# Expert layers of one block: where GpSimd makes low parts, where rows stay whole float32, and how one-hot tables are spread

## The chip, the cores and the metric

The kernel runs on one core of one Trainium2 chip. The metric is the device time of one execution in microseconds (us), and the median of several executions is compared. Engines are named as in the profile: PE is TensorE (PEld its weight loads), DVE is VectorE, ACT is ScalarE, POOL is GpSimd, SP is SyncE, which issues most DMAs.

## The reference

The block is a feed-forward layer, an attention layer and the same feed-forward layer again, on 4096 rows of 128 values. The feed-forward layer is what the change touches:

```python
xn = xf * rsqrt(mean(xf * xf) + eps);  probs = softmax(xn @ router_w.T)
topk_p, topk_i = top_k(probs, 2);      rw = topk_p / sum(topk_p)
dispatch = argsort(~sel, stable)[:, :capacity]          # capacity 640 rows for each of 8 experts
xg = xf[dispatch]
eout = (silu(xg @ rg) * (xg @ ru)) @ rd                 # per expert, inner width 512
routed = zeros.at[dispatch].add(eout * (w * valid))
shared = silu(x @ sg) * (x @ su) @ sd                   # every row, inner width 1024
x = x + 0.5 * (shared + routed)
```

## The kernel before

Each feed-forward layer is one program of 128 units, in 16 sections of 8. Units 0 to 47 are six chunks of 512 rows through the shared weights, units 48 to 111 the eight experts, units 112 to 127 the last two chunks. A unit n is one slice of 128 inner values: PE computes gate and up (`gate_up`, L950: six matmuls, each product as hi*hi + lo*hi + hi*lo of fp32r parts), ACT the silu (L516), DVE the product `h` (`hidden`, L786), and PE multiplies it by the down weights (`down`) three units later. PE's loop issues gate_up(n), odd jobs, down(n-3). Two pairs of PSUM banks take turns, so gate_up(n) waits for hidden(n-2). All waits are semaphores, and each engine runs its own instructions in the order written.

For `down` a unit is either *split* (list `SPLIT`): ACT makes the high part of `h` (L523), POOL (units in `LOW_POOL`, L406) or DVE (units in `LOW_DVE`, L793) the low part, and PE does three fp32r matmuls (L985); or *whole* (tuple `WHOLE`): one float32 matmul straight from `h` (L977), no parts. Before, units 0 to 7 are whole, POOL makes the low parts of units 8 to 36, DVE those of 37 to 127.

Routing runs on DVE in steps 19 to 37, behind the `hidden` of the step (`route(n)`): softmax, two best experts (units 21 to 24), weights, slots, digits of the slots, then one-hot tables `row1`, `fields` and `col1` in bfloat16 (L727 to L734). PE counts rows per expert in iteration 26 (L910) and turns the tables into row lists in four parts (L920) in iterations LIST-3 to LIST (33 to 36). DVE makes the indices after that (L738 to L748), and POOL then issues, one after another, 30 gathers of rows (L415), the low parts of expert 2's gate and up weights (`split_low`, L424 and L425), stores of results (L440) and so on. Expert 2 is first used by unit 64, whose gate_up waits for those low parts.

At the end, POOL has stored the last results; SP reads the routed rows back, two halves per chunk (L362, eight chunks); POOL adds the two halves (`sum_back`, L430) and DVE adds the sum to `x` (`add_routed`, L817), chunk 0 in step 121 to chunk 7 in step 128. In the first layer DVE also measures the rows (L824). After unit 127 ACT keeps the last down result, PE turns it (L1006) and DVE adds it (`receive`, L802).

Step or iteration n below is the pass of an engine's loop that has gate_up(n), silu(n) or hidden(n).

Of the kernel before, what the change touches and what calls it, by code (L numbers as in the profile page):

```python
# [24 lines left out]
P = 128  # L25
# [21 lines left out]
assert SEG == 2 * RT  # L47
BEFORE = 6
RUN = 8
UNITS = (CHUNKS + NE) * SEG  # L50
AHEAD = 3
SPLITS = 4
# [1 line left out]
ROW = DIM + NE  # L54
XR = 3
SECTIONS = [(c, None) for c in range(BEFORE)] + [(None, e) for e in range(NE)] + [(c, None) for c in range(BEFORE, CHUNKS)]
WHOLE = tuple(range(SEG))
SPLIT = [n for n in range(UNITS) if n not in WHOLE]
ROUTE = 19
LIST = ROUTE + 17  # L60
LOW_POOL = [n for n in SPLIT if n < LIST + 1]
LOW_DVE = [n for n in SPLIT if n not in LOW_POOL]
FIRST = SEG + 2
EARLY_T = 8
# [78 lines left out]
def build(nc, x_in, consts, table, w_qkv, w_proj, gain, router_t, rg, ru, rd, sg, su, sd, out):  # L143
    with ExitStack() as ctx:
# [3 lines left out]
        def sem(name):  # L148
# [40 lines left out]
            "ident_loaded", "few_loaded", "rest_loaded", "table_loaded", "router_loaded", "sg_loaded", "su_loaded", "sd_loaded",  # L189
            "router_high", "router_low", "sd_high", "sd_split", "first_high", "first_low", "shared_high", "shared_low",  # L190
            "tern_steps", "tern_made", "tern_turned", "tern_kept",
            "consts_b", "zero_set", "zeroed", "wd_stored", "r_summed", "r_added", "out_stored",
        )}
        s_back = [sem(f"routed_rows_back_{c}") for c in range(CHUNKS)]
        s_rows = [sem(f"routed_rows_stored_{u}") for u in range(2)]
# [24 lines left out]
        def ffn(f):  # L220
            with ExitStack() as tmp:
# [82 lines left out]
                with nc.Block() as block:  # L304
# [68 lines left out]
                    def _(pool):  # L373
# [50 lines left out]
                            pool.tensor_tensor(lo[:, 0, :], raw[:, 0, :], hi[:, 0, :], ALU.subtract)  # L424
                            pool.tensor_tensor(lo[:, 1, :], raw[:, 1, :], hi[:, 1, :], ALU.subtract).then_inc(S["w_low_gu"], 1)  # L425

                        def sum_back(c):

                            pool.wait_ge(s_back[c], 32 * (f + 1))
                            pool.tensor_tensor(back[c][:, 0], back[c][:, 0], back[c][:, 1], ALU.add).then_inc(S["r_summed"], 1)  # L430

                        def put_rows(e):

                            pool.wait_ge(S["eo_made"], E0 + e + 1)
# [27 lines left out]
                        split_low(7)  # L462
                        for e in range(4, NE):
                            put_rows(e)
                        for c in range(CHUNKS):
                            sum_back(c)
                        pool_at[0] = mine.at + mine.k

                    @block.scalar
# [118 lines left out]
                    def _(dve):  # L588
# [84 lines left out]
                        def pick(k):  # L673

                            mine.link(dve.tensor_reduce(sm[:, 2, :], key, AX, ALU.max))
                            mine.link(dve.tensor_tensor(oh[:, k, :, :], bcast(sm[:, 2, :], NE), ekey, ALU.is_equal))

                        def route(n):

                            if n == ROUTE:  # L680
# [36 lines left out]
                            elif n == ROUTE + 10:  # L717
# [4 lines left out]
                                dve.wait_ge(S["table_loaded"], 16 * (f + 1))  # L722
                                if f == 0:
                                    dve.wait_ge(S["consts_b"], 2)
                            elif n in (ROUTE + 11, ROUTE + 12):
                                k = n - ROUTE - 11
                                mine.link(dve.tensor_tensor(by_run(row1[:, k, :, :]), count_b[:, 0:NJ], by_run(bcast_at(digits[:, 1, k, :], 1, NJ)),  # L727
                                                            ALU.is_equal))
                                dve.tensor_scalar(fields[:, k, 0, :, :], row1[:, k, :, :], cst[:, C_PART:C_PART + 1], None, ALU.mult)
                                dve.tensor_tensor(fields[:, k, 1, :, :], row1[:, k, :, :], bcast_at(tile_b[:, k, :], 1, NJ), ALU.mult)\  # L730
                                   .then_inc(S["rows_made"], 1)
                            elif n in (ROUTE + 13, ROUTE + 14):
                                k = n - ROUTE - 13
                                dve.tensor_tensor(by_run(col1[:, k, :, :]), count_b, by_run(bcast_at(digits[:, 0, k, :], 1, P)), ALU.is_equal)\  # L734
                                   .then_inc(S["cols_made"], 1)
                            elif n == LIST + 1:
                                dve.wait_ge(S["listing"], f + 1)
                                mine.link(dve.tensor_copy(lists, ps[:, 7, 0:2 * NJ].rearrange("p (a j) -> p a j", a=2)))  # L738
                                mine.done(dve.tensor_scalar(ids[:, 2, :], lists[:, 1, :], float(TILES), float(ROWS), ALU.is_gt, ALU.mult))
                                mine.link(dve.scalar_tensor_tensor(out=ids[:, 0, :], in0=lists[:, 1, :], scalar=float(P),  # L740
                                                                   in1=lists[:, 0, :], op0=ALU.mult, op1=ALU.add))
                                mine.link(dve.scalar_tensor_tensor(out=ids[:, 1, :], in0=ids[:, 0, :], scalar=-float(P), in1=ids[:, 2, :],
                                                                   op0=ALU.add, op1=ALU.subtract))
                                dve.tensor_scalar(gidx[:], ids[:, 1, :], 0.0, None, ALU.max).then_inc(S["listed"], 1)
                                mine.link(dve.tensor_scalar(ids[:, 2, :], lists[:, 1, :], 0.0, FAR, ALU.is_equal, ALU.mult))
                                mine.link(dve.scalar_tensor_tensor(out=ids[:, 1, :], in0=ids[:, 0, :], scalar=-float(P), in1=ids[:, 2, :],
                                                                   op0=ALU.add, op1=ALU.add))
                                dve.tensor_scalar(sidx[:], ids[:, 1, :], 0.0, None, ALU.max).then_inc(S["lists_kept"], 1)  # L748
# [61 lines left out]

                        def add_routed(c):

                            dve.wait_ge(S["r_summed"], C0 + c + 1)
                            xc = x[:, TPB * c:TPB * (c + 1), :]
                            if c < CHUNKS - 1:
                                dve.wait_ge(S["x_added"], C0 + c + 1)
                            dve.tensor_tensor(xc, xc, back[c][:, 0], ALU.add).then_inc(S["r_added"], 1)  # L817

                        def remeasure(c):

# [781 lines left out]
```

## Time and profile before

| | |
|---|---|
| median of 3 runs | 1070.05 us (1067.91 to 1070.26) |
| profiled execution, time | 1069.62 us |
| profiled execution, span | 1067.8 us |
| first layer, attention, second layer | 0 to 312, 312 to 764, 764 to 1067.8 us |

The span is the time from the first to the last instruction in the profile; the time of that execution is 1.8 us more. Starts are counted from the span's start. A matmul's row shows its whole latency (0.39 us for 512 columns), while the next one starts 0.23 us later, so a PE period is read from start to start. "idle before" is how long the engine had nothing running ahead of the row, with what ended it.

### The profile page before, as it was taken

The page shows a single profiled execution, that of the slowest core. Times are in us where ns is not written, and L with a number is a line of the kernel's source. Part 1 is how long each engine was busy: PE and PEld are TensorE (multiplying, and loading weights), DVE is VectorE, ACT ScalarE, POOL GpSimd, SP SyncE. Part 2 cuts the span into 40 slices and gives each one's busy share as a digit, 9 for nine tenths or more (in the row PEclk, how much of TensorE's full clock was granted, in tenths as well). Part 3 has the DMA queues.
Part 4 walks back from the last instruction along what each step waited for, and adds up shares of the span by engine and source line. Part 5 has one row for each costly group of instructions (what it writes and reads, how often), then busy time and mean ns, then how long its engine had stood idle before and what let it go on. Part 6 is the DMA issues. An engine that isn't in the chain of part 4 may idle for free. (4 is left out here: it accounts for less than half of the span.)

```text
span 1067.8 us, 18775 instructions
## 1 busy us (share of the span) xinstructions
PE 936.2 (88%) x6691; PEld 685.4 (64%) x6691; DVE 740.8 (69%) x1425; ACT 614.1 (58%) x1023; POOL 472.2 (44%) x436
## 2 busy tenths in 40 slices
PE   3998899999943769999989999999699889999996
PEld 2676689998732435555555555554366668889984
DVE  5548677886786887777777887683244693788766
ACT  3555246776523447867666867757455533667653
POOL 2384457767522105161515241000136543776854
PEclk9999899999965699999999999999889999999998
DMA  8151112331500000000000000000033320223117
GB/s 239 40 177 28 45 30 50 95 91 45 158 15 0 1 2 2 2 1 3 2 4 2 2 2 1 3 1 2 11 99 94 104 64 11 54 78 108 41 61 211
DMA packets 79902, 52.85 MB, mean 49 GB/s; under 512 B 13376, under 2 KB 72640, under 8 KB 79808
## 3 DMA queue, kind: packets, MB, share of 16 engines
q1 hardware_dynamic: 73216, 39.68, 12.9%
q0 software_dynamic: 5120, 10.82, 3.7%
q10 hardware_dynamic: 1472, 1.12, 0.4%
q8 instruction: 56, 0.92, 0.4%
q14 instruction: 38, 0.31, 0.1%
HBM read 31.28 MB, written 20.19 MB: 48 GB/s over the span
## 5 line engine op out<-in xcount | busy, mean ns | idle before, releaser
L1408 DVE TENSOR_REDUCE a_negm<-ps 128x1 bf16<-128x384 f32 (+3 forms) x352 | 217.8, 640 | 65.9 <-PE ps L1502 63.4
L516 ACT ACTIVATE silu<-ps 128x512 f32<-128x512 f32 (+1 forms) x256 | 132.8, 519 | 219.1 <-PE ps L950 218.5
L786 DVE TENSOR_TENSOR h<-ps,silu 128x512 f32<-128x512 f32 (+1 forms) x256 | 150.5, 588 | 153.2 <-ACT silu L516 150.4
L1313 ACT ACTIVATE a_pm<-ps 128x1024 f32<-128x1024 f32 x160 | 164.1, 1028 | 77.0 <-PE ps L1523 75.3
L1500 PE MATMUL ps<-a_kt,a_qt 128*128 128x384 bf16 (+3 forms) x512 | 138.2, 313 | 17.5 <-DVE a_negm L1408 15.5
L523 ACT CAST h_hi<-h 128x320 fp32r<-128x320 f32 (+1 forms) x240 | 126.7, 528 | 28.1 <-DVE h L786 28.1
L1521 PE MATMUL ps<-a_qt,a_kt 128*128 128x384 bf16 (+3 forms) x512 | 116.4, 302 | 8.2 <-DMA a_qt<-a_nmt 3.9
L406 POOL TENSOR_TENSOR h_lo<-h,h_hi 128x512 fp32r<-128x512 f32 x58 | 78.5, 1355 | 98.2 <-ACT h_hi L523 98.1
L793 DVE TENSOR_TENSOR h_lo<-h,h_hi 128x320 fp32r<-128x320 f32 (+1 forms) x182 | 115.8, 636 | 0.0
L1500 PEld LDWEIGHTS ps<-a_kt,a_qt 128*128 128x128 bf16 x512 | 51.3, 101 | 95.4 <-DVE a_negm L1408 65.2
L1502 PE MATMUL ps<-mask_qk,ident_b 128*128 128x128 bf16 x512 | 101.1, 226 | 0.0
L440 POOL DMA_INDIRECT routed_rows<-second,sidx x80 | 82.6, 1032 | 34.8 <-issue 22.3
L1537 PE MATMUL ps<-a_pm,a_v 128*32 128x512 f32 (+3 forms) x1024 | 95.5, 444 | 1.1 <-ACT a_yt L1301 1.1
L415 POOL DMA_INDIRECT first<-xn_rows,gidx x80 | 82.9, 1037 | 26.1 <-issue 23.0
L1523 PE MATMUL ps<-mask_kq,ident_b 128*128 128x128 bf16 x512 | 93.5, 220 | 0.0
L950 PE MATMUL ps<-xt_hi,sg_hi 128*128 128x512 f32 x128 | 62.5, 488 | 20.9 <-DVE h L786 14.5
L950 PE MATMUL ps<-xgthi,whi 128*128 128x320 f32 x256 | 80.4, 314 | 0.0
L950 PE MATMUL ps<-xgtlo,whi 128*128 128x320 f32 x256 | 79.0, 309 | 0.0
L950 PE MATMUL ps<-xgthi,wlo 128*128 128x320 f32 x256 | 78.8, 308 | 0.0
L1521 PEld LDWEIGHTS ps<-a_qt,a_kt 128*128 128x128 bf16 x512 | 50.3, 98 | 41.5 <-issue 9.6
L1236 POOL TENSOR_TENSOR a_kn<-a_rc,a_r 128x128 bf16<-128x128 f32 x16 | 6.5, 430 | 141.1 <-DVE a_r L1402 141.1
L1226 POOL TENSOR_TENSOR a_ms<-a_ms,neg_half 128x80 f32<-128x80 f32 x5 | 65.8, 13152 | 2.4 <-DVE a_ms L1358 2.4
(239 smaller groups left out, 2132.1 us busy)
## 6 DMA issues: line engine op xcount, KB each, us to landing
routed_rows<-zero SPq DMA_DIRECT2D x16, 512.0 KB, 5.7
first<-routed_rows SPq DMA_DIRECT2D x20, 256.0 KB, 5.1
xn_rows<-xn SPq DMA_DIRECT2D x16, 256.0 KB, 2.4
wraw<-rg SPq DMA_DIRECT2D x16, 256.0 KB, 3.0
wraw<-ru SPq DMA_DIRECT2D x16, 256.0 KB, 3.6
wraw<-rd SPq DMA_DIRECT2D x16, 256.0 KB, 4.0
wraw<-routed_rows SPq DMA_DIRECT2D x12, 256.0 KB, 4.5
x<-x_in SPq DMA_DIRECT2D x4, 512.0 KB, 9.7
```

The lines of the kernel that those rows point to most:

```text
L516: act.activation(s_[:, n % 2, 0:width(n)], ps[:, 2 * (n % 2), 0:width(n)], ACT.Silu).then_inc(S["silu_made"], 1)
L523: act.copy(hs[0][:, at % SPLITS, 0:width(n)], h_[:, n % SPLITS, 0:width(n)]).then_inc(S["h_hi"], 1)
L786: dve.tensor_tensor(h_[:, n % SPLITS, 0:w], ps[:, 2 * (n % 2) + 1, 0:w], s_[:, n % 2, 0:w], ALU.mult)\
L793: dve.tensor_tensor(hs[1][:, q, 0:w], h_[:, r, 0:w], hs[0][:, q, 0:w], ALU.subtract).then_inc(S["lo_by_dve"], 1)
L950: mm = pe.matmul(ps[:, 2 * (n % 2) + bank, 0:width(n)], w[a], rhs[b], start=(j == 0), stop=(j == len(parts) - 1))
L1313: act.activation(pm[j % 2][:, c, :], ps[:, bank:bank + 2, :].rearrange("p b c -> p (b c)"), ACT.Exp, scale=SC).then_inc(A["exp_made"], 1)
L1408: dve.tensor_reduce(negm[:, t, h:h + w], src, AX, ALU.max, negate=True).then_inc(A["m_reduced"], 1)
L1500: pe.matmul(bank[:, i * keys:(i + 1) * keys], qt[p][:, head // 2, t * P:(t + 1) * P], kt[p][:, 2 * j + head % 2, 0:keys], start=True, stop ...
L1502: mm = pe.matmul(bank[:, (i + 1) * keys - P:(i + 1) * keys], ident_b[:], mask_qk[:], start=False, stop=True)
L1521: pe.matmul(out_, kt[p][:, 2 * j + r % 2, k * P:(k + 1) * P], qt[p][:, 2 * j + r // 2, k * P:SEQ], start=True, stop=False)
L1523: mm = pe.matmul(out_[:, 0:P], ident_b[:], mask_kq[:], start=False, stop=True)
L1537: mm = pe.matmul(ps[32 * r:32 * r + 32, BO, k * P:SEQ], v1[p][:, k, j, :], pm[j % 2][:, c, o:o + SEQ - k * P], start=(i == 0), stop=(i == ...
```

## The change

`WHOLE` also takes in units 19 to 38 (the 20 of routing) and the last 8 units (120 to 127). `LOW_POOL` shrinks to units 8 to 18; `LOW_DVE` is then units 39 to 119. LIST moves from 36 to 38. The row tables keep their six operations and the column tables are cut in halves, and both are spread over steps 30 to 36 instead of 30 to 33. `sum_back` goes away, and `add_routed` waits for the DMA itself and adds both halves.

```diff
+ROUTE = 19
+LIST = ROUTE + 19
...
-WHOLE = tuple(range(SEG))
+WHOLE = (*range(SEG), *range(ROUTE, LIST + 1), *range(UNITS - SEG, UNITS))
 SPLIT = [n for n in range(UNITS) if n not in WHOLE]
-ROUTE = 19
-LIST = ROUTE + 17
-LOW_POOL = [n for n in SPLIT if n < LIST + 1]
+LOW_POOL = [n for n in SPLIT if n < ROUTE]
 LOW_DVE = [n for n in SPLIT if n not in LOW_POOL]
...
-                        def sum_back(c):
-
-                            pool.wait_ge(s_back[c], 32 * (f + 1))
-                            pool.tensor_tensor(back[c][:, 0], back[c][:, 0], back[c][:, 1], ALU.add).then_inc(S["r_summed"], 1)
-
...
-                        for c in range(CHUNKS):
-                            sum_back(c)
...
+                            elif n == ROUTE + 11:
+                                rows(0)
+                                tile_numbers(0)
+                            elif n == ROUTE + 12:
+                                slot_numbers(0)
+                                rows(1)
+                            elif n == ROUTE + 13:
+                                tile_numbers(1)
+                                slot_numbers(1)
+                            elif n in (ROUTE + 14, ROUTE + 15, ROUTE + 16, ROUTE + 17):
+                                k, h = divmod(n - ROUTE - 14, 2)
+                                part = slice(h * P // 2, (h + 1) * P // 2)
+                                last = dve.tensor_tensor(by_run(col1[:, k, part, :]), count_b[:, part], by_run(bcast_at(digits[:, 0, k, :], 1, P // 2)),
+                                                         ALU.is_equal)
+                                if h == 1:
+                                    last.then_inc(S["cols_made"], 1)
...
-                            dve.wait_ge(S["r_summed"], C0 + c + 1)
+                            dve.wait_ge(s_back[c], 32 * (f + 1))
                             xc = x[:, TPB * c:TPB * (c + 1), :]
                             if c < CHUNKS - 1:
                                 dve.wait_ge(S["x_added"], C0 + c + 1)
-                            dve.tensor_tensor(xc, xc, back[c][:, 0], ALU.add).then_inc(S["r_added"], 1)
+                            mine.link(dve.tensor_tensor(xc, xc, back[c][:, 0], ALU.add))
+                            dve.tensor_tensor(xc, xc, back[c][:, 1], ALU.add).then_inc(S["r_added"], 1)
```

POOL's instructions of a layer, from the last first weights to the first gathers; `h_lo` is the low part of `h`, x is how many stand in a row:

```order
 L398 CAST whi_0<-wraw 128x512
 L400 TENSOR_TENSOR wlo_0<-wraw,whi_0 128x512
-L406 TENSOR_TENSOR h_lo<-h,h_hi 128x512 x21
+L406 TENSOR_TENSOR h_lo<-h,h_hi 128x512 x3
 L415 DMA first<-xn_rows,gidx 128x136 x30
 L424 TENSOR_TENSOR wlo_0<-wraw,whi_0 128x512
```

Eighteen low parts are gone from this place, and nothing takes their place ahead of the gathers.

DVE before, steps 30 to 34, where the tables are made (`h` is `hidden`, tables lie in `first` and `second`):

```order
L727 TENSOR_TENSOR first<-count,second 128x1280
L729 TENSOR_SCALAR second<-first,cst 128x1280
L730 TENSOR_TENSOR second<-first,tile_b 128x1280
L786 TENSOR_TENSOR h<-ps,silu 128x512
L727 TENSOR_TENSOR first<-count,second 128x1280
L729 TENSOR_SCALAR second<-first,cst 128x1280
L730 TENSOR_TENSOR second<-first,tile_b 128x1280
L786 TENSOR_TENSOR h<-ps,silu 128x512
L734 TENSOR_TENSOR first<-count,second 128x4096
L786 TENSOR_TENSOR h<-ps,silu 128x512
L734 TENSOR_TENSOR first<-count,second 128x4096
```

and with the change, steps 30 to 35 (two more such steps follow):

```order
L673 TENSOR_TENSOR first<-count,second 128x1280
L678 TENSOR_TENSOR second<-first,tile_b 128x1280
L798 TENSOR_TENSOR h<-ps,silu 128x512
L682 TENSOR_SCALAR second<-first,cst 128x1280
L673 TENSOR_TENSOR first<-count,second 128x1280
L798 TENSOR_TENSOR h<-ps,silu 128x512
L678 TENSOR_TENSOR second<-first,tile_b 128x1280
L682 TENSOR_SCALAR second<-first,cst 128x1280
L798 TENSOR_TENSOR h<-ps,silu 128x512
L744 TENSOR_TENSOR first<-count,second 128x2048
L798 TENSOR_TENSOR h<-ps,silu 128x512
L744 TENSOR_TENSOR first<-count,second 128x2048
```

At most two table operations now stand between two `hidden`, and a column table comes in two halves.

DVE in steps 121 to 123 of the second layer, before:

```order
L786 TENSOR_TENSOR h<-ps,silu 128x512
L793 TENSOR_TENSOR h_lo<-h,h_hi 128x512
L817 TENSOR_TENSOR x<-x,first 128x512
L786 TENSOR_TENSOR h<-ps,silu 128x512
L793 TENSOR_TENSOR h_lo<-h,h_hi 128x512
L817 TENSOR_TENSOR x<-x,first 128x512
```

and with the change:

```order
L798 TENSOR_TENSOR h<-ps,silu 128x512
L829 TENSOR_TENSOR x<-x,first 128x512
L830 TENSOR_TENSOR x<-x,first 128x512
L798 TENSOR_TENSOR h<-ps,silu 128x512
L829 TENSOR_TENSOR x<-x,first 128x512
L830 TENSOR_TENSOR x<-x,first 128x512
```

The low part of a step is replaced by a second addition of the same size.

## Rows read from the trace of the kernel before

**Rows 1.** The page's part 1: busy time, share of the span and instructions.

```profile
PE 936.2 (88%) x6691; PEld 685.4 (64%) x6691; DVE 740.8 (69%) x1425; ACT 614.1 (58%) x1023; POOL 472.2 (44%) x436
```

**Rows 2.** Windows, units 22 to 41: from:to, sum; busy PE PEld DVE ACT POOL; PEclk; DMA share; GB/s.

```profile
82.70:148.40 65.70, 57.78 (x286) 45.81 (x285) 47.25 (x70) 25.75 (x46) 29.12 (x22) 0.95 0.13 33
```

**Rows 3.** Timeline of PE, routing of layer 1: start, duration, work, [idle before, releaser].

```profile
97.73 1.94 PE L910 MATMUL ps<-second,ones_b 128*128 128x248 bf16 x31
...
101.00 0.60 PE L1006 MATMUL ps<-cst,dt 128*128 128x128 f32 x4
...
120.09 2.60 PE L920 MATMUL ps<-second,first 128*128 128x80 bf16 x16 [3.56 <-DVE first L734]
...
137.77 0.50 PE L950 MATMUL ps<-xt_hi,sg_hi 128*128 128x512 f32 x1
...
146.28 0.39 PE L950 MATMUL ps<-xt_hi,sg_hi 128*128 128x512 f32 x1
...
148.38 0.39 PE L950 MATMUL ps<-xt_hi,sg_hi 128*128 128x512 f32 x1
```

**Rows 4.** Timeline of PE, a whole unit's down and the next matmul.

```profile
40.72 1.02 PE L977 MATMUL ps<-h,sd_f 128*128 128x512 f32 x2
41.81 0.39 PE L950 MATMUL ps<-xt_lo,sg_hi 128*128 128x512 f32 x1
```

**Rows 5.** Timeline of DVE, routing of layer 1.

```profile
92.57 0.42 DVE L670 TENSOR_TENSOR xn<-xn,second 128x256 f32<-128x256 f32 x1
93.03 1.49 DVE L671 TENSOR_TENSOR xn<-xn,cst 128x256 f32<-128x256 f32 x1
94.55 0.69 DVE L786 TENSOR_TENSOR h<-ps,silu 128x512 f32<-128x512 f32 x1
...
114.04 0.81 DVE L727 TENSOR_TENSOR first<-count,second 128x1280 bf16<-128x1280 bf16 x1
...
117.76 2.27 DVE L734 TENSOR_TENSOR first<-count,second 128x4096 bf16<-128x4096 bf16 x1
...
140.98 1.00 DVE L739 TENSOR_SCALAR xn<-xn 128x40 f32<-128x40 f32 x1
```

**Rows 6.** Timeline of POOL, layer 1: a low part, the first gather, expert 2's low parts.

```profile
92.94 1.29 POOL L406 TENSOR_TENSOR h_lo<-h,h_hi 128x512 fp32r<-128x512 f32 x1 [1.74 <-ACT h_hi L523]
...
143.45 1.25 POOL L415 DMA_INDIRECT first<-xn_rows,gidx  x1 [1.51 <-DVE gidx L744]
...
183.07 1.30 POOL L424 TENSOR_TENSOR wlo<-wraw,whi 128x512 fp32r<-128x512 f32 x1
```

**Rows 7.** Timeline of PE, layer 1: unit 64, the first of expert 2.

```profile
188.04 0.39 PE L950 MATMUL ps<-xgthi,whi 128*128 128x320 f32 x1
```

**Rows 8.** Tail of layer 2: PE, DVE, POOL, SP's queue; last, page part 6.

```profile
1042.05 0.39 PE L950 MATMUL ps<-xt_hi,sg_hi 128*128 128x512 f32 x1
...
1061.91 0.63 PE L985 MATMUL ps<-h_hi,sd_lo 128*128 128x512 f32 x1
...
1064.37 0.69 DVE L802 SCALAR_TENSOR_TENSOR x<-ps,x 128x512 f32<-128x512 f32 x1 [2.93 <-PE ps L1006]
...
1051.47 1.78 DVE L817 TENSOR_TENSOR x<-x,first 128x512 f32<-128x512 f32 x1
...
1051.05 5.03 POOL L430 TENSOR_TENSOR wraw<-wraw 128x512 f32<-128x512 f32 x3
...
1044.68 5.57 SPq L362 DMA_DIRECT2D wraw<-routed_rows  x6
...
wraw<-routed_rows SPq DMA_DIRECT2D x12, 256.0 KB, 4.5
```

**Rows 9.** Timelines of the tail of layer 1.

```profile
286.01 4.91 POOL L430 TENSOR_TENSOR first<-first 128x512 f32<-128x512 f32 x3 [1.33 <-DMA first<-routed_rows]
...
288.41 0.86 DVE L824 BATCH_NORM_STATS2 st<-x 128x6 f32<-128x128 f32 x4
...
309.49 0.69 DVE L802 SCALAR_TENSOR_TENSOR x<-ps,x 128x512 f32<-128x512 f32 x1 [2.86 <-PE ps L1006]
```

More of the change, by code:

```diff
@@ L191, in build @@
             "tern_steps", "tern_made", "tern_turned", "tern_kept",
-            "consts_b", "zero_set", "zeroed", "wd_stored", "r_summed", "r_added", "out_stored",
+            "consts_b", "zero_set", "zeroed", "wd_stored", "r_added", "out_stored",
         )}
@@ L676, in pick, with rows, tile_numbers, slot_numbers @@
                             mine.link(dve.tensor_tensor(oh[:, k, :, :], bcast(sm[:, 2, :], NE), ekey, ALU.is_equal))
+                        def rows(k):
+                            mine.link(dve.tensor_tensor(by_run(row1[:, k, :, :]), count_b[:, 0:NJ], by_run(bcast_at(digits[:, 1, k, :], 1, NJ)),
+                                                        ALU.is_equal))
+                        def tile_numbers(k):
+                            dve.tensor_tensor(fields[:, k, 1, :, :], row1[:, k, :, :], bcast_at(tile_b[:, k, :], 1, NJ), ALU.mult)
+                        def slot_numbers(k):
+                            dve.tensor_scalar(fields[:, k, 0, :, :], row1[:, k, :, :], cst[:, C_PART:C_PART + 1], None, ALU.mult)\
+                               .then_inc(S["rows_made"], 1)
                         def route(n):
@@ L724, in route @@
                                     dve.wait_ge(S["consts_b"], 2)
[L725 to L735, printed above, removed]
+                            elif n == ROUTE + 11:
[14 more added lines that the diff above has]
+                                    last.then_inc(S["cols_made"], 1)
                             elif n == LIST + 1:
```

## Prediction

> **What bounds the kernel now.** I read the busy shares first: PE is busy 88% of the span, DVE 69% [rows 1]. So a stretch is PE's unless its timeline shows PE waiting; attention, which the diff doesn't touch, lies between the two layers. In a stretch where PE is fed, two units start 2.10 us apart, and that is nine split matmuls of 0.233 us [rows 3]. Two places of each layer are worse than this.
>
> The first is routing. The window of units 22 to 41 is 65.70 us long and PE is busy 57.78 of it; the granted clock averages 0.95, so part of it ran at the lower of PE's two levels, 1.2 instead of 2.4 GHz [rows 2]. PE's own work at full clock is 20 units of 2.10 (42.0), the counts (1.9), two transposes (0.5 each) and four list parts of 2.33 each (the next unit's start less the part's: 137.77 - 135.44), 9.3 [rows 3]; with 0.5 for some five matmuls that follow another kind of work (0.50 us instead of 0.39) that is 54.7. So 11 us per layer are lost: 7.9 of idle time, the rest mostly clock. DVE is what comes late. One of its operations on 128x256 takes 0.42 us, the next 1.49 [rows 5]; the slow one ends at 94.52, 0.29 after POOL's low part that began at 92.94 and took 1.29 [rows 6]. Both read SBUF, and DVE gets its result only when POOL has finished. And the list part at 120.09 waited 3.56 us for a column table [rows 3].
>
> The second is the tail, where POOL's sums do the same: DVE's add at 1051.47 takes 1.78 us instead of 0.69 while POOL sums for 5.03 us on end [rows 8]. From unit 123, at 1042.05, to the last down at 1061.91 there are 19.9 us; at 2.10 a unit and 0.70 a down it would be about 13.
>
> **The change, part by part.** *Whole downs.* A whole down starts at 40.72; 41.81 is the second matmul of the gate_up behind it [rows 4]. Less the slot of the first, 0.23, the down occupies PE for 0.86 us. A split one is three of 0.233, 0.70. So 28 more whole units per layer cost 0.16 each where PE is the bound, 56 x 0.16 = 9.0 us over both layers, which the gains below must exceed. They take PE's inputs one step earlier (from `h`, not from parts), so no wait is added, and ACT loses one cast and POOL or DVE one subtraction per unit, none of which is on the path.
>
> The Trainium skill, page "FP8 and Floating Point Precision", section "TensorE Precision Notes", has true float32 at four passes against one. By four slots of 0.233 an estimate is 0.93 a down, 0.23 more than split, 12.9 us for the 56 and a result 3.9 later than mine. The row's 0.86 is what the sum goes by.
>
> *Routing.* POOL has nothing between the low part of unit 18 and the gathers, so DVE's operations there should take their short times: two tables of at most 0.81 and a `hidden` of 0.69 are 2.3 us in steps 30 to 32, a half column table (half of 2.27) and `hidden` are 1.8 in steps 33 to 36 [rows 5]. A PE period is now 2.10 + 0.16 = 2.26, and PE has a unit of slack, the two pairs of banks; the column tables end a step or more ahead of the list parts that need them. So the stretch should run at PE's pace: 54.7 + 20 x 0.16 + 0.3 for one stall where ACT changes its function table, about 58.3. Unit 42 then starts 7.3 us earlier than 148.38. Later cover: the attention constants that DVE makes between `hidden` in layer 1 also move two steps, and hide in the same slack; if that cover went, each would cost its overhang over 2.26 only.
>
> *The lists.* They are ready two units later. The first gather started 143.45 - 137.77 = 5.68 us after unit 37 started [rows 3, 6]; of that, an index operation took 1.00 us for 40 columns [rows 5], which I price at 0.3 when POOL is idle. After: about 5.0 after unit 39. Unit 39 starts three periods ahead of unit 42 (141.1 - 6.8 = 134.3), so the first gather starts at 139.2, 4.3 earlier. From first gather to `split_low` took 39.6 us, 30 of about 1.3 us on POOL alone [rows 6], and the two low parts end 2.6 after 183.07, at 185.7; after, 181.4. Unit 64 started at 188.04 [rows 7]; with 7.3 saved it would start at 180.7, so it waits for the low parts until 181.4, and the layer is 6.65 ahead, not 7.3. Behind that POOL's queue is 4.3 ahead and PE 6.65, so 2.3 us of POOL's slack in the experts are used up; I take it that they are there, since its work per expert is unchanged (the rival below is the other case). For layer 2, the same program, I take the same 6.65.
>
> *The tail of layer 2.* POOL is out of it. DVE's step is `hidden` and two adds, at most 3 x 0.69 = 2.1 us, under 2.26 [rows 8]. The added wait is DVE's for the DMA, in order; behind it is the next `hidden`, for which silu has done its part, and behind that PE's next but one unit. SP issues the last of the reads at 1044.68 + 5.57, its landing 4.5 later at about 1054.1 [rows 8]; the eighth add stands in step 128, after the last `hidden`, and the others come at one per 1.5 to 1.8 us, ahead of PE's 2.26. So PE sets the pace: from unit 123's start 1.40 for its gate_up, 0.43 for transposes and 0.86 (2.69), four units of 2.26 and three downs of 0.86 end at 1042.05 + 14.3 = 1056.4; before, 1061.91 + 0.43 = 1062.3. That is 6.0 less; the last transposes, which ran at the lower clock in the rows before, could bring up to 0.5 more. I take 6.2.
>
> *The tail of layer 1.* Here DVE also measures the rows (0.86 for four, 0.78 start to start), and two adds (1.32), this and `hidden` (0.60) are 2.70 us, above 2.26: DVE is the bound. Chunk 1's halves land at about 286.0, where POOL began to sum them [rows 9]. From there: 2.10, `hidden` and one `receive` 1.20, 2.10, four steps of 2.70, one add of 1.32: 17.5, so the last `receive` starts at 303.5 instead of 309.49 [rows 9]: 6.0 less.
>
> **Sum.** 2 x 6.65 + 6.0 + 6.2 = 25.5. The profiled execution took 1069.62, so the changed one should take 1044.1; the median of the runs is 0.43 above the profiled one: 1044.5. Both terms of each layer already hold the 0.16 per whole down.
>
> **Rivals.** *The forecast* (1040 to 1048 with the errors of its own terms): 62%.
>
> *POOL's queue sets the pace after routing.* The gathers are only 4.3 ahead, each about 1.3 us on POOL; if unit 64 and what follows it (results put back, the next low parts) tie the experts to POOL's queue, each layer gains 4.3 to 4.5 there, not 6.65: 1069.6 - 2 x 4.4 - 12.2, about 1049. For it: unit 64 already waits 0.7 by my sum. Against it: between the low parts and unit 64 there were 2.4 us of slack before. The low parts also block DVE's subtractions of the experts. In the Trainium skill, page "SBUF — State Buffer", section "Who interferes with whom", an instruction of DVE with two SBUF inputs and one of GpSimd exclude each other for the whole of an instruction. The 1.49 us in rows 5 agrees with that, and by it the block moves with the low parts rather than going away. 15%.
>
> *DVE waits in order for the reads.* If the landing of a chunk comes after its step's `hidden`, the wait holds the next `hidden` and so PE. For it: the reads land 1.5 to 1.8 us apart, only somewhat faster than the units. If half of the tails' gain goes, 1069.6 - 13.3 - 6, about 1050.5. 11%.
>
> *More than forecast*: the full 7.3 in both layers, full clock in the tails: 1038 to 1041. 6%.
>
> *The change doesn't do what it says*: DVE's long operations are not due to POOL, so routing stays where it is. The lists are then two units (4.2) and 0.16 x 20 later, some 4 per layer more, and the tails give 12 at most: 1069.6 + 8 - 12, about 1066. 3%.
>
> *Slower*: a whole down costs more where gate_up and down alternate than in rows 4, for example by a drain on either side. The point where it decides is (25.5 + 9.0) / 56 = 0.62 us of excess per whole down, that is 1.31 us instead of 0.86. At twice the row, 1.72, the 56 cost 57 instead of 9, and the result is 1069.6 - 34.5 + 57, about 1092. Against it: rows 4 stand between gate matmuls just as the new ones do. 3%.
>
> **How the numbers follow.** The likeliest case gives 1044.5. What tells a change from none is about 0.2%, 2 us. The range takes in the forecast's own spread downward (the 0.5 of clock in each tail, the 0.65 per layer of waiting that may not occur, and 2 for the stall prices), 1040, and upward both rivals of partial gain, 1052; it leaves out parts of the last three, about 1 in 10, and of the tails. Faster 0.94, within 0.2% 0.02, slower 0.04.
>
> **What would show it.** Periods of 2.26 between units 22 and 42 without idle time ended by DVE, and a granted clock near 1.0 there; a whole down of 0.86; unit 42 at about 141.1, the first gather at 139.2, unit 64 at 181.4; the last `receive` of layer 1 at about 296.8 (303.5 less the 6.65 before it), and in the last tail PE ending its downs 14.3 after unit 123 starts. I am wrong if DVE's operations stay long with POOL idle, if a whole down takes over 1 us, or if unit 64 waits longer on POOL than 1 us.

## The result, and the profile after

| | before | changed |
|---|---|---|
| median | 1070.15 us (1067.91 to 1070.47, 4 runs) | 1053.89 us (1053.29 to 1055.93, 4 runs) |
| profiled execution, time | 1069.62 us | 1053.29 us |
| profiled execution, span | 1067.8 us | 1051.5 us |

The ratio is 0.9856, 95% interval [0.9837, 0.9875]: 13.4 to 17.4 us less. The forecast was 25.5 less, 1044.5, with a range of 1040 to 1052. The direction was right, the size was not.

The two profiled executions differ by 16.3 us of span, and where PE starts the same unit in both tells where they come from. "Ahead" is the start before less the start after.

| stretch | forecast | measured |
|---|---|---|
| start to unit 20, layer 1 | 0 | -0.3 |
| layer 1, units 20 to 42 | 7.3 | 8.2 |
| layer 1, units 20 to 120 (holds the line above) | 6.65 | 2.65 |
| tail of layer 1, to its last `receive` | 6.0 | 5.8 |
| attention and layer 2 to unit 20 | 0 | -2.5 |
| layer 2, units 20 to 42 | 7.3 | 8.3 |
| layer 2, units 20 to 120 (holds the line above) | 6.65 | 4.2 |
| tail of layer 2 | 6.2 | 6.4 |
| sum, without the two lines held in others | 25.5 | 16.3 |

Routing and both tails did what the forecast says. What is missing lies behind routing, in the experts (6.4 us over both layers), and in attention (2.5), which no edit touches.

The page's part 1 of the changed kernel, which answers to [rows 1]:

```profile
PE 931.6 (89%) x6583; PEld 678.2 (64%) x6635; DVE 715.1 (68%) x1425; ACT 583.8 (56%) x967; POOL 398.9 (38%) x384
```

The windows view of units 22 to 41 of layer 1, as in [rows 2], and of the first units of expert 2 in layer 1 and in layer 2:

```profile
82.98:140.41 57.43, 57.43 (x265) 41.80 (x264) 35.09 (x68) 14.87 (x25) 1.30 (x2) 1.00 0.14 34
183.30:187.20 3.90, 3.83 (x16) 3.83 (x17) 1.27 (x3) 0.79 (x2) 3.12 (x4) 0.56 0.69 213
933.80:938.00 4.20, 4.18 (x18) 4.18 (x19) 1.25 (x4) 1.30 (x4) 3.15 (x4) 0.61 0.62 219
```

The first line is a stretch in which PE never waits, at a granted clock of 1.00; before it was 65.70 us with 57.78 busy at 0.95. The other two show a granted clock of 0.56 and 0.61, so PE ran mostly at the lower of its two levels there, and the timeline of PE shows what came ahead of it:

```profile
138.16 0.79 PE L963 MATMUL ps<-xt_hi,sg_hi 128*128 128x512 f32 x1
...
183.37 0.41 PE L963 MATMUL ps<-xgthi,whi 128*128 128x320 f32 x1 [3.78 <-POOL wlo L425]
...
184.26 0.47 PE L963 MATMUL ps<-xgtlo,whi 128*128 128x320 f32 x1
...
188.09 0.31 PE L963 MATMUL ps<-xgthi,whi 128*128 128x320 f32 x1
...
192.77 0.41 PE L998 MATMUL ps<-h_hi,whi 128*128 128x320 f32 x1 [0.48 <-DVE h_lo L805]
...
933.82 0.41 PE L963 MATMUL ps<-xgthi,whi 128*128 128x320 f32 x1 [3.16 <-POOL wlo L425]
```

138.16 is unit 41; unit 42 follows at 140.41, 2.25 later. 183.37 is unit 64 [rows 7]: 3.78 us without work until POOL had finished expert 2's low parts (3.16 in layer 2). The matmuls behind it take 0.47 instead of 0.31 us, and units 64 to 66 stand 2.22 and 2.06 us apart, before 1.40 and 1.35: 1.5 us more. So the wait costs twice.

POOL's timeline in layer 1, from the first gather to the low parts, answers to [rows 6]:

```profile
138.80 1.25 POOL L415 DMA_INDIRECT first<-xn_rows,gidx  x1 [58.50 <-DVE gidx L756]
140.35 1.00 POOL L415 DMA_INDIRECT first<-xn_rows,gidx  x1 [0.31 <-issue]
141.66 1.34 POOL L415 DMA_INDIRECT first<-xn_rows,gidx  x1 [0.30 <-issue]
...
180.83 1.28 POOL L424 TENSOR_TENSOR wlo<-wraw,whi 128x512 fp32r<-128x512 f32 x1
182.04 1.27 POOL L425 TENSOR_TENSOR wlo<-wraw,whi 128x512 fp32r<-128x512 f32 x1
...
189.80 1.32 POOL L424 TENSOR_TENSOR wlo<-wraw,whi 128x512 fp32r<-128x512 f32 x1
```

The first gather starts where it was forecast. But the 30 take 42.0 us to the low parts instead of 39.6; 12 of them take over 1.06 us, against 3 before. In layer 2 it is 40.9 and 39.8 us, 8 and 5; the second profiles of both kernels (e7 and e8 below) count the same. DVE's timeline says why; the first two lines are the operation of [rows 5] that took 1.49 us, now 0.43, and the low part in which the gather of 141.66 began, and the last is the `receive` that answers to 309.49 of [rows 9]:

```profile
90.10 0.43 DVE L664 TENSOR_TENSOR xn<-xn,cst 128x256 f32<-128x256 f32 x1
...
141.45 0.68 DVE L805 TENSOR_TENSOR h_lo<-h,h_hi 128x512 fp32r<-128x512 f32 x1
...
283.63 0.69 DVE L829 TENSOR_TENSOR x<-x,first 128x512 f32<-128x512 f32 x1 [0.96 <-DMA first<-routed_rows]
...
301.35 0.69 DVE L814 SCALAR_TENSOR_TENSOR x<-ps,x 128x512 f32<-128x512 f32 x1
```

Apart from the first of each layer, the long gathers are those that start while a low part `h_lo`, or now and then another operation of DVE between operands in SBUF, is already running: the one of 141.66 starts 0.21 after it, 0.47 ahead of its end, and takes 1.34; it ends about 0.87 after the low part does, and so do the others. A gather that starts first takes 1.00, and a low part that starts behind it keeps its 0.68. The Trainium skill, page "SBUF — State Buffer", section "Who interferes with whom", says that a DVE instruction with two SBUF inputs and a GpSimd one that reads SBUF exclude each other: the one that comes first holds the port pair they share until it is done, and the other stands still. Where the low part comes first the rows agree, also for an indirect DMA's issue; the same section reports a probe in which a `tensor_tensor` of DVE did not stall a DMA of GpSimd, and there the 1.34 instead of 1.00 us here decides. Where the gather comes first the rows differ, as the low part behind it is not held. DVE makes low parts at these units in the kernel before, too; what differs is where the gathers fall among them. The forecast took POOL's low parts out of DVE's way and didn't ask what DVE's own low parts do to POOL.

The tail of layer 2, PE's timeline with unit 123 and the last downs, and DVE's `receive`:

```profile
1032.14 0.39 PE L963 MATMUL ps<-xt_hi,sg_hi 128*128 128x512 f32 x1
...
1043.08 3.60 PE L990 MATMUL ps<-h,sd_f 128*128 128x512 f32 x8
...
1048.05 0.69 DVE L814 SCALAR_TENSOR_TENSOR x<-ps,x 128x512 f32<-128x512 f32 x1 [0.35 <-PE ps L1019]
```

The downs end 14.5 us after unit 123 starts (14.3 was forecast; 20.5 before by [rows 8], read the same way, to the end of the last row).

### The profile page after: what moved, and what is told of

Same layout as the page of the kernel before. It is cut to its first block and busy times, and to the rows that moved or that the text cites. A ratio compares the mean times of both kernels' runs of the same rounds, so it can differ in the third digit from the quotient of the medians.

```text
span 1051.5 us, 18447 instructions
## 1 busy us (share of the span) xinstructions
PE 931.6 (89%) x6583; PEld 678.2 (64%) x6635; DVE 715.1 (68%) x1425; ACT 583.8 (56%) x967; POOL 398.9 (38%) x384
## 5 line engine op out<-in xcount | busy, mean ns | idle before, releaser
L1513 PE MATMUL ps<-a_kt,a_qt 128*128 128x128 bf16 (+3 forms) x488 | 128.9, 309 | 16.2 <-DVE a_negm L1421 14.5
L415 POOL DMA_INDIRECT first<-xn_rows,gidx x80 | 86.4, 1080 | 140.1 <-DVE gidx L756 116.9
L1534 PE MATMUL ps<-a_qt,a_kt 128*128 128x384 bf16 (+3 forms) x484 | 109.0, 298 | 4.3 <-DMA a_qt<-a_nmt 3.5
L805 DVE TENSOR_TENSOR h_lo<-h,h_hi 128x320 fp32r<-128x320 f32 (+1 forms) x162 | 102.0, 629 | 0.0
L516 ACT CAST h_hi<-h 128x320 fp32r<-128x320 f32 (+1 forms) x184 | 92.2, 501 | 4.1 <-DVE h L798 4.1
L963 PE MATMUL ps<-xt_hi,sg_hi 128*128 128x512 f32 x128 | 73.6, 575 | 7.3 <-DVE su_lo L622 3.3
L990 PE MATMUL ps<-h,sd_f 128*128 128x512 f32 x144 | 73.6, 599 | 1.2 <-DVE h L798 1.2
```

Source lines behind the costliest of these rows:

```text
L415: pool.indirect_dma_start(out=xg[:, j, :], out_offset=None, in_=xn_dram, in_offset=bass.IndirectOffsetOnAxis(gidx[:, j:j + 1], 0), bounds_ ...
L805: dve.tensor_tensor(hs[1][:, q, 0:w], h_[:, r, 0:w], hs[0][:, q, 0:w], ALU.subtract).then_inc(S["lo_by_dve"], 1)
L963: mm = pe.matmul(ps[:, 2 * (n % 2) + bank, 0:width(n)], w[a], rhs[b], start=(j == 0), stop=(j == len(parts) - 1))
L990: pe.matmul(ps[:, PD, :], sd_f[:, t, :], h_[:, n % SPLITS, :], start=(t == 0), stop=(t == SEG - 1))\
L1513: pe.matmul(bank[:, i * keys:(i + 1) * keys], qt[p][:, head // 2, t * P:(t + 1) * P], kt[p][:, 2 * j + head % 2, 0:keys], start=True, stop ...
L1534: pe.matmul(out_, kt[p][:, 2 * j + r % 2, k * P:(k + 1) * P], qt[p][:, 2 * j + r // 2, k * P:SEQ], start=True, stop=False)
```

## The experiments

All ratios are to the kernel before, in runs on the same chip. A difference "by the ratios" is that of two such ratios, times 1070 us. "Ahead" in this part is counted from unit 20 of the layer, unless said otherwise.

### e1: expert 2's low parts ahead of the last five gathers

```diff
-                        for e in range(6):
+                        for e in range(5):
                             gather_rows(e)
                         split_low(2)
+                        gather_rows(5)
                         put_rows(0)
```

> The changed kernel with one thing moved in POOL's queue: the low parts of expert 2's weights stand ahead of the last five gathers (expert 5's), not behind them. Theory A (the missing gain was lost because unit 64 waits 3.8 us for these low parts at the end of POOL's queue, and PE then runs at its lower clock for some units): unit 64 no longer waits on POOL, PE stays about 7.5 us ahead of the kernel before up to there and loses less than 1 us behind it; about 4.5 us less in layer 1 and 3 in layer 2, so 1046.4 us (1045 to 1048). Rival B (the experts lose time for another reason than the place of the low parts in the queue): 1053 to 1054.5, with the wait moved to another row.

Measured: 1048.09 us (1046.85 to 1049.19, 5 runs), ratio 0.9795 [0.9775, 0.9815], 6.5 us under the changed kernel by the ratios. The next low parts on POOL and what PE waits for, by the timelines of POOL and PE:

```profile
175.26 1.30 POOL L424 TENSOR_TENSOR wlo<-wraw,whi 128x512 fp32r<-128x512 f32 x1
...
191.19 1.30 POOL L424 TENSOR_TENSOR wlo<-wraw,whi 128x512 fp32r<-128x512 f32 x1
...
193.76 0.41 PE L964 MATMUL ps<-xgthi,whi 128*128 128x320 f32 x1 [1.19 <-POOL wlo L425]
```

Unit 64 starts at 180.22 without a wait, the clock stays at 1.00, and at unit 68 PE is still as far ahead as at unit 63 (8.7 us in layer 1). Theory A holds for units 63 to 68. It was too hopeful behind, and the time is just over its range: in layer 1 unit 72 now waits 1.19 us for expert 3's low parts, since the five gathers stand ahead of them, and at 203.13 PE waits another 0.62 us for a low part of DVE that stands behind POOL's subtractions for expert 4. By unit 80, 2.7 us are lost in layer 1, and 2.3 in layer 2, where all the waits are for DVE.

### e2: the routing part alone

```diff
-WHOLE = (*range(SEG), *range(ROUTE, LIST + 1), *range(UNITS - SEG, UNITS))
+WHOLE = (*range(SEG), *range(ROUTE, LIST + 1))
...
+                        for c in range(CHUNKS):
+                            sum_back(c)
...
-                            dve.wait_ge(s_back[c], 32 * (f + 1))
+                            dve.wait_ge(S["r_summed"], C0 + c + 1)
...
-                            mine.link(dve.tensor_tensor(xc, xc, back[c][:, 0], ALU.add))
-                            dve.tensor_tensor(xc, xc, back[c][:, 1], ALU.add).then_inc(S["r_added"], 1)
+                            dve.tensor_tensor(xc, xc, back[c][:, 0], ALU.add).then_inc(S["r_added"], 1)
```

> The changed kernel with its tail undone: units 120 to 127 are split again and POOL sums the two halves of the rows read back. Theory A (the tails gave what was forecast, 5.8 us in layer 1 and 6.4 in layer 2 by the profile, and only the stretch between routing and the experts fell short): 1066 us (1065 to 1067.5). Rival B (the tails gain only part, and the rest came from attention or from chance): under 1063.

Measured: 1064.76 us (1063.82 to 1066.58, 6 runs), ratio 0.9953 [0.9934, 0.9971]. That is just under A's range and above B's: between this and the changed kernel the tails are worth 10.4 us by the ratios, each with an interval of 2 us. By the traces, the old tails cost 6.4 us more in layer 1 and 6.2 in layer 2; 0.9 of the difference is that unit 64 to 72 of layer 2 lost less here, and 0.8 is attention. The tail terms stand.

### e3: the tables not spread, lists two units earlier

```diff
-LIST = ROUTE + 19
+LIST = ROUTE + 17
...
-                            elif n == ROUTE + 11:
-                                rows(0)
-                                tile_numbers(0)
+                            elif n in (ROUTE + 11, ROUTE + 12):
+                                rows(n - ROUTE - 11)
+                                tile_numbers(n - ROUTE - 11)
+                                slot_numbers(n - ROUTE - 11)
...
+                                dve.tensor_tensor(by_run(col1[:, k, :, :]), count_b, by_run(bcast_at(digits[:, 0, k, :], 1, P)), ALU.is_equal)\
+                                   .then_inc(S["cols_made"], 1)
```

> The changed kernel with the tables as before: six row operations in steps 30 and 31, whole column tables in steps 32 and 33, LIST at 36 and units 19 to 36 whole. Theory A (POOL's queue sets the pace up to unit 64, so what counts is when the lists are ready): the lists come two periods (4.5 us) earlier, less about 1 us of stalls, the first gather starts near 135.5 instead of 138.8 us, the wait of unit 64 shrinks below 1 us, and the clock does not fall; 1047 us (1045 to 1050). Rival C (the spread is what keeps PE fed; without it DVE's steps of about 2.5 to 2.8 us and a wait for the first column table before the list part eat what the earlier lists bring): 1053 to 1056.

Measured: 1048.36 us (1047.34 to 1052.33, 5 runs), ratio 0.98 [0.9779, 0.9822], in A's range; but the first gather starts at 137.87, not at 135.5. The timelines of PE and POOL:

```profile
114.94 2.58 PE L925 MATMUL ps<-second,first 128*128 128x80 bf16 x16 [1.49 <-DVE first L738]
117.25 0.77 PE L955 MATMUL ps<-xt_hi,sg_hi 128*128 128x512 f32 x1
...
137.87 1.25 POOL L415 DMA_INDIRECT first<-xn_rows,gidx  x1 [57.02 <-DVE gidx L748]
...
178.74 1.31 POOL L424 TENSOR_TENSOR wlo<-wraw,whi 128x512 fp32r<-128x512 f32 x1
```

The wait for the first column table is there as C says, 1.49 us, and the matmuls behind it take 0.77 and 0.63 us instead of 0.39: the lower clock again (0.67 granted from 117 to 122 us). Unit 42 is 5.1 us ahead from unit 20 on, 3.1 less than with the spread. Yet nothing is lost after that: the same 5.1 stand at unit 120 (5.0 in layer 2), because the low parts are ready 2 us earlier and PE is later by itself. So the spread gives PE 3 us in each layer that the wait of unit 64 takes away again, with more. By the medians it was the wrong edit for the time as a whole, as long as POOL's order stands: 6 us by the ratios. The trace shows less of this, as the profiled execution (1052.33 us) is the slowest of the five: it is 1.0 us ahead of that of the changed kernel, 3.2 from unit 20 to 120 of the two layers, less 2.2 in attention, the tails and the start.

### e4: units 39 to 47 whole too

```diff
-WHOLE = (*range(SEG), *range(ROUTE, LIST + 1), *range(UNITS - SEG, UNITS))
+WHOLE = (*range(SEG), *range(ROUTE, BEFORE * SEG), *range(UNITS - SEG, UNITS))
```

> The changed kernel with units 39 to 47 whole too, so that DVE makes no low part until unit 48, while POOL issues the first twenty or so gathers. Theory A (a gather that starts while DVE subtracts a low part, two inputs from SBUF, waits for its end: 1.1 to 1.5 us instead of 1.00): all those gathers take 1.00 us, the 30 last about 39.6 us instead of 42.0 in layer 1 and 40.9 in layer 2, and unit 64, which waits for the queue anyway, starts that much earlier; the 9 x 0.16 us that PE pays per layer lie under that wait. 1050 us (1048.5 to 1051.5). Rival D (the gathers are slow for another reason, such as DMA traffic): the gathers and the time stay, 1053 to 1055.

Measured: 1051.47 us (1050.69 to 1052.9, 5 runs), ratio 0.9824 [0.9804, 0.9843]. POOL's timeline in layer 1:

```profile
138.74 1.25 POOL L415 DMA_INDIRECT first<-xn_rows,gidx  x1 [58.49 <-DVE gidx L756]
140.29 1.00 POOL L415 DMA_INDIRECT first<-xn_rows,gidx  x1 [0.31 <-issue]
141.59 1.01 POOL L415 DMA_INDIRECT first<-xn_rows,gidx  x1 [0.30 <-issue]
...
177.91 1.30 POOL L424 TENSOR_TENSOR wlo<-wraw,whi 128x512 fp32r<-128x512 f32 x1
```

With DVE's low parts of units 39 to 47 gone (and ACT's casts with them), the gathers take 39.2 us (2 of 30 over 1.06) in layer 1 and 39.6 (4) in layer 2, and the low parts of expert 2 come 2.9 us earlier in layer 1; the time is 3.4 us under the changed kernel by the ratios, though PE pays for nine more whole downs. Theory A, at the slow end of its range; D falls, as the gathers did get shorter. The gain in time is less firm than that in the gathers: the profiled execution, the slowest of the five, is only 0.4 us ahead of that of the changed kernel, since of 3.1 us gained from unit 20 to 120 of the two layers attention takes 2.4 back.

### e5: stores and expert 3's low parts ahead of the last gathers

```diff
-                        for e in range(6):
+                        for e in range(5):
                             gather_rows(e)
                         split_low(2)
                         put_rows(0)
                         split_low(3)
+                        gather_rows(5)
```

> The changed kernel with POOL's queue in another order: low parts of expert 2, the first stores, low parts of expert 3, and only then the last five gathers. In e1 unit 64 no longer waited, but PE fell back by 2.7 us in layer 1 and 2.2 us in layer 2 between units 68 and 80. Theory A (that is the same thing one expert later: expert 3's low parts end late in POOL's queue): the fall is gone, PE stays about 7.5 us ahead from unit 42 to 120 in both layers, 1043.3 us (1041.5 to 1045). Rival B (the loss there is DVE's own, from low parts that POOL's subtractions block, wherever they stand): 1047 to 1048.5, with the loss at other units.

Measured: 1046.16 us (1044.13 to 1046.59, 5 runs), ratio 0.9767 [0.9754, 0.978]: the best of all, about 9.5 us under the changed kernel by the ratios. PE is 8.0 us ahead at unit 120 of layer 1 and 7.6 in layer 2, where the changed kernel has 2.65 and 4.2, so theory A holds in both layers. Its range of times is missed by 1.2 us: attention took 529.9 us here and 526.6 in the profile that the sum starts from. What is left of B are three waits, one in layer 1 and two in layer 2, by PE's timeline:

```profile
203.29 0.42 PE L999 MATMUL ps<-h_hi,whi 128*128 128x320 f32 x1 [0.51 <-DVE h_lo L806]
...
924.26 0.42 PE L999 MATMUL ps<-h_hi,whi 128*128 128x320 f32 x1 [0.65 <-DVE h_lo L806]
```

The first is for a low part that stood behind both of POOL's subtractions for expert 4; with the units around it, it costs 0.9 us, and layer 2 has the same. The second is for one that stood behind those for expert 2 in layer 2, and costs 1.2 us.

### e6: the spread alone in routing

```diff
-WHOLE = (*range(SEG), *range(ROUTE, LIST + 1), *range(UNITS - SEG, UNITS))
+WHOLE = (*range(SEG), *range(UNITS - SEG, UNITS))
...
-LOW_POOL = [n for n in SPLIT if n < ROUTE]
+LOW_POOL = [n for n in SPLIT if n < LIST + 1]
```

> The changed kernel with units 19 to 38 split again and their low parts on POOL: only the spread of the tables, with its lists two units later, and the tail are left. Theory A (POOL's low parts are what stretches DVE's operations in routing): operations of 1 to 2 us instead of 0.4 to 0.7 stay, unit 42 is at most 2 us ahead of the kernel before, the gathers start about 2 us later than before, and unit 64 waits longer; 1065 us (1061 to 1069). Rival B (the long column tables alone made the stalls, and the spread removes them): unit 42 is 8 us or more ahead, 1053 or less.

Measured: 1060.9 us (1057.47 to 1062.01, 5 runs), ratio 0.9903 [0.9886, 0.9919], just under A's range (1061 to 1069). DVE's timeline, with the operation that takes 0.43 in the changed kernel and 1.40 to 1.49 before, and a half column table, which takes 1.22 in the changed kernel; then unit 64 on PE:

```profile
94.43 1.48 DVE L664 TENSOR_TENSOR xn<-xn,cst 128x256 f32<-128x256 f32 x1
...
119.12 1.72 DVE L744 TENSOR_TENSOR first<-count,second 128x2048 bf16<-128x2048 bf16 x1
...
191.04 0.63 PE L963 MATMUL ps<-xgthi,whi 128*128 128x320 f32 x1 [5.41 <-POOL wlo L425]
```

DVE's operations are as long as before, and unit 64 waits 5.4 us: the mechanism of A. Its sizes were too dark: unit 42 is 2.9 us ahead in layer 1 and 4.3 in layer 2, not at most 2, so the spread is worth 3 to 4 us of the 8 that routing gained. The rest is what the absence of POOL gave, less what the 20 whole downs cost PE.

### e7 to e11: how long attention takes

e7 is the kernel before and e8 the changed kernel, profiled once more. e9 (the kernel before), e10 and e11 (the changed kernel) make some row statistics once more ahead of attention:

```diff
                         if f == 0:
+                            dve.wait_ge(S["r_added"], C0 + CHUNKS)
+                            dve.wait_ge(S["x_added"], C0 + CHUNKS)
+                            for i in range(8):
+                                t = TPB * BEFORE + i % 8
+                                mine.link(dve.bn_stats(st[:, t, :], x[:, t, :]))
                             for c in range(BEFORE, CHUNKS):
                                 remeasure(c)
```

> The kernel before, profiled once more, for the length of attention, which no edit touches. From the last receive of layer 1 to unit 20 of layer 2 it took 526.6 us in the first profile, and 528.2 to 531.5 us in the profiles of the changed kernel and of four variants. Theory A (it varies by some us from one execution to the next, whatever the kernel): anything from 526 to 532 us. Rival B (the change makes attention longer by 2.5 us): 526.6 us within 0.3.

> The changed kernel, profiled once more, for the same length, 529.1 us in its first profile. Theory A (it varies by some us from one execution to the next): anything from 526 to 532 us. Rival B (the change itself makes it longer): 529.1 us within 0.3.

> The kernel before, with eight row statistics on DVE made once more ahead of attention, whose results are then overwritten by the same values: attention starts some 2 us later after the last receive, and nothing else changes. Attention took 526.6 and 526.7 us in two profiles of the kernel before, 528.7 and 529.1 in two of the changed kernel (from the last receive to unit 20 of layer 2), so it repeats within one kernel and differs between kernels. Theory A (what differs is where the stretches of lower clock in the first 200 us of attention fall on its work, which hangs on its start): with the delay taken off, the length changes by 1 us or more, to 528 or above. Rival B (the kernel's edits reach into attention in another way): 526.7 within 0.3 with the delay taken off.

> The changed kernel with the same eight statistics more ahead of attention. Theory A (it hangs on the start against the clock's stretches): with the delay taken off, the length differs from 528.9 us by 1 us or more. Rival B (the edits reach into attention in another way): 528.9 within 0.4.

> The changed kernel with sixteen statistics more ahead of attention, twice the delay. Theory A (it hangs on the start against the clock's stretches): with the delay taken off, the length differs from that with eight, and from 528.9 us, by 1 us or more in at least one of the two cases. Rival B: 528.9 within 0.4.

The times were 1071.33, 1051.82, 1074.7, 1055.51 and 1061.46 us, one execution each. The length of attention, from the last `receive` of layer 1 to unit 20 of layer 2, and in the delayed kernels less what the first reduction of attention came later (3.25 us, 5.87 with sixteen):

| kernel | us |
|---|---|
| before, twice | 526.6, 526.7 |
| before, later | 527.7 |
| e6, e1, e2 | 527.0, 528.1, 528.3 |
| changed, twice | 529.1, 528.7 |
| changed, later by 8 and by 16 | 528.5, 529.3 |
| e5, e3, e4, e12 | 529.9, 529.9, 531.5, 532.0 |

It repeats within 0.4 us in the two kernels that were profiled twice and spreads over 5.4 between kernels, of which the others have one profile each. So theory A of e7 and e8, a spread of some us from one execution to the next, falls, and B holds for the kernel before and nearly for the changed one. But e9 moves it by 1.1 with nothing in attention's work changed, and e10 and e11 by 0.4 at most, so the start alone explains a part at best; A of e9 has its 1 us, though not the 528 it names, and A of e10 and e11 falls. What makes attention 2.1 to 2.5 us longer in the changed kernel stays open. By PE's timeline, in the first profile of the changed kernel, 1.3 us of it have come by 95 us after the last `receive`, and 1.0 come at 480.60, a wait for a DMA that the kernel before has not at that place:

```profile
480.60 0.22 PE L1536 MATMUL ps<-mask_kq,ident_b 128*128 128x128 bf16 x1 [1.29 <-DMA a_qt<-a_nmt]
```

### e12: the price of a whole down by itself

```diff
-WHOLE = (*range(SEG), *range(ROUTE, LIST + 1), *range(UNITS - SEG, UNITS))
+WHOLE = (*range(SEG), *range(ROUTE, BEFORE * SEG), *range(UNITS - SEG, UNITS))
```

(to the kernel of e5)

> The kernel of e5 (POOL's queue reordered) with units 39 to 47 whole too, the price of a whole down by itself in a stretch where PE is fed. Theory A (0.16 us a whole down, and with POOL's queue out of the way faster gathers are worth nothing): in the trace PE loses 9 x 0.16 = 1.4 us between units 42 and 51 of each layer against e5 and does not get it back; 2.9 us more than e5, about 1047.6 us by the ratio of e5. Rival B (faster gathers still help, as they did in e4, or the low parts of DVE cost PE more than the whole downs): as e5 or less, 1044.7 or below by the ratio.

Measured: 1049.28 us (1048.3 to 1050.73, 4 runs), ratio 0.9804 [0.9788, 0.982], 4 us more than e5 by the ratios, of which 2.1 are attention. PE's timeline of e12, units 42 and 53 of layer 1:

```profile
140.44 0.80 PE L964 MATMUL ps<-xt_hi,sg_hi 128*128 128x512 f32 x1
...
164.26 0.31 PE L964 MATMUL ps<-xgthi,whi 128*128 128x320 f32 x1
```

and the same two of e5:

```profile
141.19 0.79 PE L964 MATMUL ps<-xt_hi,sg_hi 128*128 128x512 f32 x1
...
163.59 0.31 PE L964 MATMUL ps<-xgthi,whi 128*128 128x320 f32 x1
```

23.82 against 22.40 us: 1.42 for nine whole downs, 0.158 each, and 1.41 in layer 2. That is theory A. In layer 1 it is not given back (1.5 less ahead at unit 120); in layer 2 1.2 of it is, since the wait of e5 at 924.26, just ahead of unit 62, does not occur. The 4 us as a whole are over A's 2.9, with the 2.1 of attention in them. The Trainium skill, page "FP8 and Floating Point Precision", section "TensorE Precision Notes", counts four passes for true float32; an estimate from that, by four slots of 0.233, is an excess of 0.23. The measured 0.158 decides.

## Why the prediction was wrong, step by step

**Whole downs.** Right: 0.16 forecast, 0.158 in e12, and PE's period in routing is 2.26.

**Routing.** Right in kind, 8.2 and 8.3 us instead of 7.3: PE doesn't wait at all and the clock is at 1.00. That POOL's low parts stretched DVE is shown by e6. (The forecast's own terms, 54.7 + 3.2 + 0.3, make 58.2 us and not 58.3, and so 7.5 us; the stretch took 57.4.)

**The lists.** The first gather was right (138.80, forecast 139.2). The step that failed is the one behind it, the wait of unit 64: "unit 64 ... waits for the low parts until 181.4, and the layer is 6.65 ahead", with its follower that 2.3 us of POOL's slack in the experts "are there". The low parts ended at 183.3, and unit 64 waited 3.78 us, where the forecast had 0.7 and named over 1 us as a sign of being wrong. Four things were missing from it. First, the gathers were taken over at 39.6 us from a stretch in which few of them happened to start inside a low part of DVE; they took 42.0 and 40.9 (e4 gives 39.2 and 39.6 without the low parts of units 39 to 47). Second, before, unit 63 had lost about 0.9 us (1.6 in layer 2) to a low part that stood behind the same subtractions (186.02 below); with that gone, PE reached unit 64 8.5 ahead in layer 1, so the wait was 3.78, not 0.7. Third, the wait was priced at its length, but the clock fell after it: 1.5 us more in layer 1, 1.2 in layer 2. Fourth, POOL was still late at its next subtractions (189.80), which block DVE's low parts and then PE (0.48 us at 192.77 alone). Together layer 1 was 2.65 and layer 2 4.2 ahead, instead of 6.65 each: 6.4 of the 9.2 us that were missed. e1, which takes the wait of unit 64 away, gives 6.0 and 6.3, and e5, which takes that of unit 72 away too, 8.0 and 7.6. The row of the kernel before, by PE's timeline:

```profile
186.02 0.41 PE L985 MATMUL ps<-h_hi,whi 128*128 128x320 f32 x1 [0.64 <-DVE h_lo L793]
```

This was the rival on POOL's queue, which had 15%; it should have been the forecast. Its price, 4.4 us per layer and about 1049 us, was still too hopeful for layer 1. The sum itself said that PE would be 6.65 ahead and the queue 4.3, and that unit 64 would wait: in a queue that is already waited for, each later term decides.

**The tails.** Right: 5.8 and 6.4 against 6.0 and 6.2, and e2 bears them out. DVE did wait for the reads in order: 0.96 us at 283.63 in layer 1, where it was in the sum, and up to 1.53 us in layer 2, where PE has no wait until the last transposes. That rival falls. (The last landing in layer 2, by the forecast's own terms, is 1054.75 and not 1054.1; nothing hung on it.)

**Attention.** It was taken as unchanged without a row on how firm that is. It took 2.5 us more, which no rival had; the cause is open (above). The last 0.3 us were lost ahead of unit 20.

## What to carry to other kernels

When an engine is sped up, look at the next queue that hands it work and make the sum along that queue, with every instruction at the price that it has beside its new neighbours; a gain of 8 us on PE was worth 2.65 and 4.2 here until five gathers, not needed for long, were moved behind the low parts of two experts that were. A lock between two engines has two sides: after taking the work of one off the other's path, count what the other does to it. Price a wait with the lower clock that can follow it, from a row where that happened.

## What the runs showed of the hardware

The issue of an indirect DMA on POOL is held by a subtraction of DVE with both inputs in SBUF if that runs already: 1.34 instead of 1.00 us in the row of 141.66, and 12 of 30 gathers at over 1.06 (the first of the layer, which is long in every run shown, among them); an issue begun ahead of the subtraction isn't held, nor is the subtraction. After a wait of 3.78 us the granted clock was 0.56 over the next 3.9 us; in e3 a wait of 1.49 was followed by matmuls of 0.63 instead of 0.39 us; in e1 one of 1.19 was not followed by a lower clock (1.00 from 192 to 196 us). And attention, a stage that no edit touches, took 526.6 to 532.0 us in the kernels profiled here, within 0.4 us in each of the two that were profiled twice.
